# An edge convolution with a scatter-max over 200,000 sorted edges: set-up in another order, one more picked step, a finer last group

## The chip, the cores and the metric

One core of one Trainium2 chip runs the kernel as one launch. The metric is the device time of the launch in microseconds (us), the median of several executions. TensorE (PE) multiplies matrices, VectorE (DVE), ScalarE (ACT) and GpSimd (POOL) work on tiles in on-chip memory, SyncE (SP) issues most of the transfers (DMA).

## The reference

There are N = 6250 nodes with C = 64 features and E = 200,000 edges sorted by their destination. BatchNorm over the nodes, an edge network with a hidden layer of 128, a maximum over the edges of each destination, and a residual LayerNorm:

```python
mean = jnp.mean(x, axis=0); var = jnp.mean(jnp.square(x - mean), axis=0)
xn = (x - mean) * jax.lax.rsqrt(var + BN_EPS) * gamma + beta
xi = xn[dst]; xj = xn[src]
feat = jnp.concatenate([xi, xj - xi], axis=-1)
h = jax.nn.relu(feat @ W1 + b1)
msg = h @ W2 + b2
agg = jax.ops.segment_max(msg, dst, num_segments=N_NODES)
agg = jax.nn.relu(jnp.where(jnp.isfinite(agg), agg, 0.0))
out = _layernorm(x + agg, axis=-1)
```

## The kernel before

**Set-up.** BatchNorm and the first layer are folded into two tables in HBM. The A table holds x·(W1a − W1b) as three bf16 pieces (`a_dram`), the destination's part of the hidden layer; the B table holds x·W1b in f32 (`b_dram`), the source's part. There are TN = 49 tiles of nodes. TensorE transposes x into `xt` (L1062) and the source indices (L1051, L1077, `transpose_src`), VectorE casts these to `src_ix` (L770, L835, `take_src`). The column statistics give `fold_ready`. `table_tiles(g)` (L1086) then computes two units of the A table side by side, four tiles each, into two of four PSUM banks `ps_a`; ScalarE and VectorE split them into pieces (L596, L823, L602, L829), and SP stores them (L377, counted by `a_out`). There are 13 units. The B table follows through the same banks (L1118; copies by ScalarE L620 and VectorE L855 into the staging `b_st`), and SP stores it in 14 transfers (L391, counted by `b_first` and `b_out`). Some of `b_st` lies in the A table's staging slots, so these copies wait for A stores. VectorE then checks whether the edges are in order (L858 to L876) and sets `flag_ready`, which SP, GpSimd and ScalarE wait for; only the branch that it opens in this case ("windowed") is told of here. In it SP loads the first window's rows of the A table (L406, `load_table`), and for the next windows `load_window`: keys (L365), the table's rows (two of L406) and the maximum's resets (L370).

**The loop.** There are 98 windows of destinations and two steps per window, NI = 196 steps of 512 edges on either half of the edge list. A step's hidden layer is a one-hot of the destination times the window's rows of the A table (ScalarE L640, L644; TensorE L1207), plus the source's part, with ScalarE's Relu (L688). The source's part comes in one of three ways. The first NX = 12 gathered steps gather raw rows of x (GpSimd L494, `gather`, 92 issues), which TensorE transposes and multiplies (L1174, L1216). The other gathered steps gather rows of the B table, eight issues each (L511, `gather_wide`), into NXB = 8 slots of `xb`, and TensorE transposes them into the sum (L1197). The PICKED = 28 picked steps gather nothing: one-hots of the source over all 49 node tiles (VectorE L916) select the rows by matmuls (L1138, L1145) in the steps ahead, as many tiles per step as `fill` says, up to 9; L1214 brings them in. Then come the messages (L1182), a running maximum over the sorted edges (VectorE's scan, L988), the turn back (L1188), ScalarE's `take_rows` (L683), VectorE's pick of each destination's last edge (L969) and the sums (L1226). The order of the work on each engine is written out by hand. The first window's rows are held in `ps_acc`, built from the keys (L1167, L627).

**The end of a group.** Windows are normalised in groups of seven: `norm_sum` (from L926, with `add_bias`), `norm_square` on ScalarE (L667), `norm_var`, `norm_std` on ScalarE (L671) and `norm_scale` (L951). The last seven windows are two groups, of five and of two; their rows are written by GpSimd (`scatter`, L526), one issue per window, the last two behind the last group. All other rows go out by SP.

**Order on GpSimd's queue:** `src_ix_ready` of 2, the 92 issues of `gather`, `flag_ready`, `src_ix_ready` of 5, then the wide gathers, the first behind all B stores, the third to the eighth behind the transposes that empty their slots, the others behind L1197 of eight gathered steps before; last the scatters.

## Time and profile before

| | us |
|---|---|
| median of 3 executions | 2441.93 (2441.25 to 2450.03) |
| the profiled execution | 2445.54 |
| its span | 2443.8 |

| engine | busy us in the span | share |
|---|---|---|
| TensorE | 1793.2 | 73% |
| TensorE, weight loads | 936.7 | 38% |
| VectorE | 1291.8 | 53% |
| GpSimd | 1284.1 | 53% |
| ScalarE | 862.2 | 35% |

The rows of the profile give, for an instruction, its start and duration in us from the span's beginning, the engine (PEld is TensorE's loading of weights, SPq the transfers on SP's queue), the line of the kernel, the operation, the tiles written and read with their shapes, how many neighbours are drawn together (x4), and in square brackets how long the engine was idle ahead of it and what ended that: another engine's line, a DMA, "issue" (nothing that the profile shows) or "remote" (a signal with no recorded instruction behind it). TensorE's ends are modelled, not measured. The granted clock of TensorE (PEclk) is told in shares of the full speed of 2.4 GHz.

### The profile page before, as it was taken

The page shows a single profiled execution, that of the slowest core. Times are in us where ns is not written, and L with a number is a line of the kernel's source. Part 1 is how long each engine was busy: PE and PEld are TensorE (multiplying, and loading weights), DVE is VectorE, ACT ScalarE, POOL GpSimd, SP SyncE. Part 2 cuts the span into 40 slices and gives each one's busy share as a digit, 9 for nine tenths or more (in the row PEclk, how much of TensorE's full clock was granted, in tenths as well). Part 3 has the DMA queues.
Part 4 walks back from the last instruction along what each step waited for, and adds up shares of the span by engine and source line. Part 5 has one row for each costly group of instructions (what it writes and reads, how often), then busy time and mean ns, then how long its engine had stood idle before and what let it go on. Part 6 is the DMA issues. An engine that isn't in the chain of part 4 may idle for free.

```text
span 2443.8 us, 31624 instructions
## 1 busy us (share of the span) xinstructions
PE 1793.2 (73%) x12117; PEld 936.7 (38%) x12305; DVE 1291.8 (53%) x2061; ACT 862.2 (35%) x966; POOL 1284.1 (53%) x1356
## 2 busy tenths in 40 slices
PE   2046878777888768787878778777877878777785
PEld 1032444443444434343444334343444434443443
DVE  2044655555565555555555546555555555565563
ACT  1043433333343333333333333333333333343333
POOL 7715245556555565456555565556555565555521
PEclk6557998998899999998889999998899889898997
DMA  4153223233333232333323333233233332333320
GB/s 92 35 174 119 59 83 81 80 85 85 78 89 89 77 95 69 84 80 95 86 70 91 86 87 78 78 90 93 72 88 91 77 95 70 86 90 81 82 65 5
DMA packets 132833, 202.31 MB, mean 83 GB/s; under 512 B 74829, under 2 KB 76938, under 8 KB 132649
## 3 DMA queue, kind: packets, MB, share of 16 engines
q0 software_dynamic: 43440, 85.03, 16.4%
q1 hardware_dynamic: 87946, 115.04, 14.9%
q8 instruction: 97, 1.59, 0.3%
q10 hardware_dynamic: 1294, 0.20, 0.1%
q14 instruction: 56, 0.45, 0.1%
HBM read 189.19 MB, written 12.60 MB: 83 GB/s over the span
## 4 chain that ended last, share of the span: by engine, by line
another core or an unknown queue 39%; PE 31%; ACT 17%; DVE 6%; issue 6%; DMA 0%; ACTq 0%; SPq 0%; POOLq 0%; DVEq 0%; POOL 0%
PE ps_g L1138 10%; PE ps_g L1145 6%; PE ps_mr L1182 5%; ACT hid L688 4%; ACT best L640 4%; ACT best L644 4%; ACT best L683 3%; DVE oh L916 2%; PE ps_h L1197 2%; PE ps_acc L1226 2%; PE ps_mr L1188 2%; PE ps_h L1207 2%; DVE runmax L988 1%; PE ps_h L1214 1%
## 5 line engine op out<-in xcount | busy, mean ns | idle before, releaser
L511 POOL DMA_INDIRECT xb<-b_dram,src_ix x1248 | 1181.9, 947 | 1054.3 <-PE ps_h L1197 409.4
L916 DVE TENSOR_SCALAR oh<-ps_k 128x1024 bf16<-128x1024 bf16 x1372 | 849.3, 678 | 1.0
L1138 PE MATMUL ps_g<-oh,xtab 128*128 128x512 bf16 x2556 | 606.6, 388 | 30.4 <-issue 29.2
L969 DVE TENSOR_TENSOR best<-ps_acc,last_key 128x336 f32<-128x336 f32 x196 | 99.3, 507 | 838.8 <-remote 676.6
L1182 PE MATMUL ps_mr<-hid,w 128*64 128x512 f32 x784 | 270.2, 775 | 362.1 <-ACT best L683 315.8
L683 ACT ACTIVATE best<-ps_mr 128x512 f32<-128x512 f32 x196 | 116.9, 597 | 1112.9 <-remote 828.1
L1138 PEld LDWEIGHTS ps_g<-oh,xtab 128*128 128x128 bf16 x2744 | 258.1, 100 | 372.3 <-issue 101.3
L1145 PE MATMUL ps_g<-oh,xtab 128*64 128x512 bf16 x2744 | 377.2, 416 | 10.1 <-issue 9.3
L988 DVE TENSOR_TENSOR_SCAN runmax<-rb,runmax,ps_mr 128x512 f32<-128x512 bf16 x196 | 249.6, 1274 | 96.0 <-PE ps_mr L1182 61.6
L688 ACT ACTIVATE hid<-ps_h,bias 128x1024 f32<-128x1024 f32 x196 | 217.9, 1112 | 99.4 <-PE ps_h L1207 41.6
L644 ACT ACTIVATE best<-best,ones 126x1024 bf16<-126x1024 bf16 x196 | 225.1, 1148 | 6.4
L1182 PEld LDWEIGHTS ps_mr<-hid,w 128*64 128x64 f32 x784 | 44.2, 154 | 471.8 <-ACT best L683 380.3
L640 ACT ACTIVATE best<-kb,minus_key 126x1024 bf16<-126x1024 bf16 x196 | 224.1, 1144 | 0.0
L1145 PEld LDWEIGHTS ps_g<-oh,xtab 128*64 128x64 bf16 x2744 | 165.7, 122 | 149.5 <-issue 59.7
L1197 PE MATMUL ps_h<-ident,xb 128*128 128x128 f32 x1248 | 178.4, 279 | 44.8 <-issue 44.6
L1226 PEld LDWEIGHTS ps_acc<-best 128*42 128x42 f32 x3136 | 147.9, 145 | 162.5 <-issue 151.2
L1197 PEld LDWEIGHTS ps_h<-ident,xb 128*128 128x128 f32 x1248 | 145.7, 143 | 55.2 <-issue 54.9
L1226 PE MATMUL ps_acc<-best 128*42 128x65 f32 x3136 | 156.2, 255 | 1.6 <-ACT best L683 1.4
L1207 PE MATMUL ps_h<-best,aw 126*128 126x512 bf16 x392 | 126.1, 399 | 14.7 <-issue 13.4
L1188 PE MATMUL ps_mr<-ident,runmax 128*128 128x128 f32 x784 | 122.6, 277 | 12.3 <-DVE runmax L988 7.5
L1188 PEld LDWEIGHTS ps_mr<-ident,runmax 128*128 128x128 f32 x784 | 96.5, 142 | 58.0 <-issue 18.1
L494 POOL DMA_INDIRECT xb<-in_x,src_ix x92 | 89.4, 972 | 30.2 <-issue 27.7
(181 smaller groups left out, 539.1 us busy)
## 6 DMA issues: line engine op xcount, KB each, us to landing
kb<-keys_dram SPq DMA_DIRECT2D x98, 504.0 KB
rb<-reset_dram SPq DMA_DIRECT2D x98, 256.0 KB
xb<-b_dram,src_ix POOLq DMA_INDIRECT x1248
src_t<-in_src SPq DMA_DIRECT2D x56, 256.0 KB
aw<-a_dram SPq DMA_DIRECT2D x196, 31.5 KB
a_dram<-oh SPq DMA_DIRECT2D x6, 672.0 KB, 3.6
xwin<-xp_dram SPq DMA_DIRECT2D x196, 10.5 KB
out<-y SPq DMA_DIRECT2D x182, 10.5 KB
```

Source lines behind the costliest of these rows:

```text
L511: pool.indirect_dma_start(xb[:, u, t, h, :], None, b_dram[:, :], bass.IndirectOffsetOnAxis(ap=src_ix[:, b, q + t, h:h + 1], axis=0))\
L640: act.activation(onehot[:, k % 2, :, :], kb[0:SR, s, :].rearrange("p (h e) -> p h e", h=2)[:, :, i * GE:(i + 1) * GE], ACT.Abs, bias=minus ...
L644: act.activation(onehot[:, k % 2, :, :], onehot[:, k % 2, :, :], ACT.Relu, bias=ones[0:SR, 0:1], scale=-1.0).then_inc(onehot_ready, 1)
L688: act.activation(hid[:, k % 2, :, :], ps_h[:, :, :], ACT.Relu, bias=bias1[:, :]).then_inc(hid_sb, 1)
L916: dve.tensor_scalar(oh[0:PN, n % NOH, :], node_keys_ps, n % TN + 0.5, None, ALU.is_equal).then_inc(oh_ready, 1)
L988: dve.tensor_tensor_scan(runmax[:, (k - 1) % 2, :], rb[:, s, i * GE:(i + 1) * GE], ps_mr[:, :], runmax[:, k % 2, GE - 1:GE], ALU.add, ALU. ...
L1138: last = pe.matmul(ps_g[:, h, :], xtab[0:PN, t, 0:2, :].rearrange("p w c -> p (w c)"), oh[0:PN, n % NOH, h * GE:(h + 1) * GE], start=t == ...
L1145: pe.matmul(ps_g[h * C:(h + 1) * C, h, :], xtab[0:PN, n % TN, 2, :], oh[0:PN, n % NOH, h * GE:(h + 1) * GE], start=False, stop=False)
L1182: last = pe.matmul(ps_mr[h * C:(h + 1) * C, :], w2[:, :], hid[:, j % 2, h, :], start=True, stop=True)
L1188: last = pe.transpose(ps_mr[:, t * P:(t + 1) * P], runmax[:, j % 2, t * P:(t + 1) * P], ident[:, :])
L1197: last = pe.matmul(ps_h[:, h, t * P:(t + 1) * P], xb[:, u, t, h, :], ident[:, :], is_transpose=True, start=t == 0, stop=False)
L1226: last = pe.matmul(ps_acc[h * 64:h * 64 + SL, p * C1:(p + 1) * C1], pick[:, j % 2, t * 2 + h, :], rows[:, j % 2, t * 2 + h, :], start=(i = ...
```

## The change

It has seven parts. (1) NFIRST = 8: only the first eight gathered steps (60 issues) are gathered at the start; the other four of the twelve (32 issues) follow behind the flag and all B stores, directly ahead of the wide gathers. (2) The B table's staging: slots 6, 7, 4, 5 of `xb`, one slot of the A staging and two of `kb`, so that only the fifth copy waits for an A store; SP issues the B stores behind the A stores, `load_table(0)` and `load_window(1)`, waits for them, and goes on with `load_window(2)`; VectorE waits for all of them ahead of its first scan. (3) ScalarE loads the parameters by four transfers instead of eight and the other three later; most of its x pieces come behind the B table. (4) VectorE prepares the destinations' keys, steps and order ahead of the statistics, the flag directly behind the A table. (5) TensorE computes the A table unit by unit (`table_unit`) and does the transposes, bias and order between its first units. (6) PICKED = 29. (7) The last two windows are two groups; the group that ends at step NI − 2 is normalised whole in that step, window NW − 2 in step NI, and its scatter doesn't wait for the last one.

```diff
...
-    PICKED = 28
+    PICKED = 29
...
+    NFIRST = 8
...
-    GROUPS = [(w, w + WB) for w in range(0, LB, WB)] + [(LB, NW - 2), (NW - 2, NW)]
+    GROUPS = [(w, w + WB) for w in range(0, LB, WB)] + [(LB, NW - 2), (NW - 2, NW - 1), (NW - 1, NW)]
...
-        b_st = [xb[:, NX // 2 + g, :, :, :] for g in range(2)] + \
-            [a_slots[:, g, 0:TG * 2 * HID].rearrange("p (t h c) -> p t h c", t=TG, h=2) for g in (3, 0, 1, 2)] + [xb[:, NX // 2, :, :, :]]
+        b_st = [xb[:, u, :, :, :] for u in (NX // 2, NX // 2 + 1, NX // 2 - 2, NX // 2 - 1)] + \
+            [a_slots[:, AS - 1, 0:TG * 2 * HID].rearrange("p (t h c) -> p t h c", t=TG, h=2)] + \
+            [kb[:, u, :].bitcast(f32).rearrange("p (t h c) -> p t h c", t=TG, h=2) for u in (NS - 1, NS - 2)]
...
-            b_table = b_dram.rearrange("(p t) c -> p t c", t=TN)
-            for g in range(AG):
-                t0, t1 = 2 * g * TG, min(TN, 2 * g * TG + 2 * TG)
-                sp.wait_ge(b_even, g + 1)
-                sp.wait_ge(b_odd, min(g + 1, AU - AG))
-                for p0, p1 in ((0, 112), (112, PN)):
-                    sp.dma_start(b_table[p0:p1, t0:t1, :], b_st[g][p0:p1, :, :, :].rearrange("p t h c -> p (t h) c")[:, 0:t1 - t0, :])\
-                        .then_inc(b_first if g == 0 else b_out, 16)
             sp.wait_ge(flag_ready, 1)
             windowed = sp.value_load(in_order[0:1, 0:1], min_val=0, max_val=1)
 
...
                 for s in range(AS):
                     sp.wait_ge(a_out[s], 32 * len(range(s, AG, AS)))
                 load_table(0)
-                for w in range(1, NS):
+                load_window(1)
+                b_table = b_dram.rearrange("(p t) c -> p t c", t=TN)
+                for g in range(AG):
+                    t0, t1 = 2 * g * TG, min(TN, 2 * g * TG + 2 * TG)
+                    sp.wait_ge(b_even, g + 1)
+                    sp.wait_ge(b_odd, min(g + 1, AU - AG))
+                    for p0, p1 in ((0, 112), (112, PN)):
+                        sp.dma_start(b_table[p0:p1, t0:t1, :], b_st[g][p0:p1, :, :, :].rearrange("p t h c -> p (t h) c")[:, 0:t1 - t0, :])\
+                            .then_inc(b_out, 16)
+                sp.wait_ge(b_out, 32 * AG)
+                for w in range(2, NS):
                     load_window(w)
                 load_src(1)
                 xw = 96 * (N // 96)
...
             def gather_wide(i):
                 k = gathered[NX + i]
                 u = wide_slot(i)
-                if i == 0:
-                    pool.wait_ge(b_first, 32)
-                    pool.wait_ge(b_out, 32 * (AG - 1))
...
             pool.wait_ge(src_ix_ready, 2)
-            for g in range(NX):
+            for g in range(NFIRST):
                 gather(g)
             pool.wait_ge(flag_ready, 1)
             windowed = pool.value_load(in_order[0:1, 0:1], min_val=0, max_val=1)
             with pool.If(windowed == 1):
                 pool.wait_ge(src_ix_ready, 5)
+                pool.wait_ge(b_out, 32 * AG)
+                for g in range(NFIRST, NX):
+                    gather(g)
                 for i in range(len(gathered) - NX):
                     gather_wide(i)
 
...
-                pool.wait_ge(y_ready, len(GROUPS))
                 for p in range(WB - 2, WB):
+                    pool.wait_ge(y_ready, len(GROUPS) - WB + p + 1)
                     scatter(p)
...
+            def twice(w, start, inner):
+                return bass.AP(tensor=w.tensor, offset=start, ap=[[0, 2], [inner, C], [1, inner]])
+
+            act.dma_start(w_b[:, :], twice(W1, C * HID, HID)).then_inc(par_in, 16)
+            act.dma_start(w_a[:, :], twice(W1, 0, HID)).then_inc(par_in, 16)
+            act.dma_start(gam[:, :], twice(gamma, 0, 1)).then_inc(par_in, 16)
+            act.dma_start(bet[:, :], twice(beta, 0, 1)).then_inc(par_in, 16)
+            act.sem_inc(g_out, 16)
...
-            for h in range(2):
-                act.dma_start(w_b[h * C:(h + 1) * C, :], W1[C:2 * C, :]).then_inc(par_in, 16)
-                act.dma_start(gam[h * C:(h + 1) * C, :], gamma.rearrange("(c a) -> c a", a=1)).then_inc(par_in, 16)
-                act.dma_start(bet[h * C:(h + 1) * C, :], beta.rearrange("(c a) -> c a", a=1)).then_inc(par_in, 16)
-                act.dma_start(w_a[h * C:(h + 1) * C, :], W1[0:C, :]).then_inc(par_in, 16)
-            act.dma_start(w2[:, :], W2).then_inc(par_in, 16)
-            act.dma_start(b1c[:, :], b1.rearrange("(c a) -> c a", a=1)).then_inc(par_in, 16)
-            act.dma_start(b2b[:, :], b2.rearrange("(a c) -> a c", a=1).to_broadcast([P, C])).then_inc(par_in, 16)
-            act.sem_inc(g_out, 16)
-            act.sem_inc(g_acc_sb, 1)
-            act.sem_inc(g_step, 6)
-
-            act.wait_ge(ones_ready, 2)
-            act.activation(bn[:, 2:3], eps_col[:, :], ACT.Sqrt).then_inc(warm, 1)
...
-            for g in range(4):
-                x_hi_piece(g)
+            act.dma_start(w2[:, :], W2).then_inc(late_in, 16)
+            act.dma_start(b1c[:, :], b1.rearrange("(c a) -> c a", a=1)).then_inc(late_in, 16)
+            act.dma_start(b2b[:, :], b2.rearrange("(a c) -> a c", a=1).to_broadcast([P, C])).then_inc(late_in, 16)
+            x_hi_piece(0)
...
-                act.wait_ge(a_ps, u // 2 + 1)
+                act.wait_ge(a_ps, u + 1)
...
-                if g >= 2:
-                    act.wait_ge(a_out[(AG + g - 2) % AS], 32 * len(range((AG + g - 2) % AS, AG, AS)))
-                if g == AG - 1:
-                    act.wait_ge(b_first, 32)
+                if g == 4:
+                    act.wait_ge(a_out[AS - 1], 32)
...
-            for g in range(4, XG):
+            for g in range(1, XG):
                 x_hi_piece(g)
...
                     if k in ends:
                         norm_square(*ends[k])
+                        if k == NI - 2:
+                            norm_std(*ends[k])
                     if k - 1 in ends:
                         norm_std(*ends[k - 1])
                 take_rows(NI - 3)
-                norm_std(*ends[NI - 2])
                 take_rows(NI - 2)
                 hidden(NI - 1)
+                norm_square(*ends[NI])
+                norm_std(*ends[NI])
                 take_rows(NI - 1)
                 norm_square(*ends[NI + 2])
                 norm_std(*ends[NI + 2])
...
+            dve.wait_ge(dst_in, 96)
+            chain(dve.tensor_scalar(win_key[:, :], dst_r[:, :, 1:2].rearrange("w h a -> w (h a)"), -1.0, None, ALU.add))
+            chain(dve.memset(win_key[0:1, 0:1], -1.0))
+            for h in range(2):
+                dve.tensor_scalar(keys[:, h, :], dst_r[:, h, 1:WE + 1], win_key[:, h:h + 1], None, ALU.subtract).then_inc(keys_ready, 1)
+            dve.tensor_tensor(step[:, :, :], dst_r[:, :, 1:WE + 2], dst_r[:, :, 0:WE + 1], ALU.subtract).then_inc(step_ready, 1)
...
+            dve.sem_inc(firsts_ready, 1)
...
             dve.wait_ge(xt_sb, AG)
...
-            def take_src(n):
-                b0, b1 = SRC_GROUPS[n]
-                dve.wait_ge(src_ps, n + 2)
...
             split_rest(0)
             for u in range(AU):
                 if u + 1 < AU:
                     split_rest(u + 1)
-                if u == 0:
-                    dve.wait_ge(src_in, 32)
-                    dve.tensor_copy(src_f[:, :, 1:NB, :], src_tv[0:SB, :, 1:NB, :]).then_inc(src_f_ready, 1)
                 split_lo(u)
-                if u in (3, 5, 7):
-                    take_src((u - 3) // 2)
-            for g in range(AU - AG):
-                dve.wait_ge(b_ps, g + 1)
-                if g >= 2:
-                    dve.wait_ge(a_out[(AG + g - 2) % AS], 32 * len(range((AG + g - 2) % AS, AG, AS)))
-                dve.tensor_copy(b_st[g][0:PN, 0:TG, 1, :], ps_a[(2 * (AG + g) + 1) % 4][0:PN, :].rearrange("p (t c) -> p t c", c=HID))\
-                    .then_inc(b_odd, 1)
-            dve.wait_ge(bias_ps, 1)
-            dve.tensor_tensor(bias1[:, :], ps_bias, b1c[:, :], ALU.add).then_inc(weights_ready, 1)
-            dve.wait_ge(win_in, 32)
...
+                if u in (1, 3, 5):
+                    take_src((u - 1) // 2)
...
             dve.tensor_scalar(in_order[:, :], order[:, 6:7], 0.0, None, ALU.is_ge).then_inc(flag_ready, 1)
+            for g in range(AU - AG):
+                dve.wait_ge(b_ps, g + 1)
+                if g == 4:
+                    dve.wait_ge(a_out[AS - 1], 32)
+                dve.tensor_copy(b_st[g][0:PN, 0:TG, 1, :], ps_a[(2 * (AG + g) + 1) % 4][0:PN, :].rearrange("p (t c) -> p t c", c=HID))\
+                    .then_inc(b_odd, 1)
+            dve.wait_ge(late_in, 48)
+            dve.wait_ge(bias_ps, 1)
+            dve.tensor_tensor(bias1[:, :], ps_bias, b1c[:, :], ALU.add).then_inc(weights_ready, 1)
...
-                    if k - 1 in ends:
+                    if k - 1 in ends and k < NI - 1:
                         norm_var(*ends[k - 1])
-                    if k - 2 in ends:
+                    if k - 2 in ends and k < NI - 1:
                         norm_scale(*ends[k - 2])
+                    if k == NI:
+                        norm_sum(*ends[NI])
                     if k == 1:
-                        dve.wait_ge(b_out, 32 * (AG - 1))
+                        dve.wait_ge(b_out, 32 * AG)
...
-                    if k in ends:
+                    if k in ends and k != NI:
                         norm_sum(*ends[k])
                     for n in range(n, upto):
                         node_onehot(n)
                     n = upto
+                    if k == NI - 2 or k == NI:
+                        norm_var(*ends[k])
+                        norm_scale(*ends[k])
                 norm_var(*ends[NI + 2])
                 norm_scale(*ends[NI + 2])
...
-            def table_tiles(g):
-                q0, q1 = g * TG, min(TH, g * TG + TG)
-                if g >= 2:
-                    pe.wait_ge(a_lo, 2 * g - 2)
+            def table_unit(u):
+                g, h = divmod(u, 2)
+                q0, q1 = g * TG, min(TH, g * TG + TG) - (1 if h and g == AG - 1 else 0)
+                if u >= 4:
+                    pe.wait_ge(a_lo, u - 3)
                 for q in range(q0, q1):
-                    for h in range(min(2, TN - 2 * q)):
-                        last = pe.matmul(ps_a[(2 * g + h) % 4][0:PN, (q - q0) * HID:(q - q0 + 1) * HID],
-                                         xt[h * C:(h + 1) * C, q * PN:(q + 1) * PN], w_ab[h * C:(h + 1) * C, :], start=True, stop=True)
+                    last = pe.matmul(ps_a[u % 4][0:PN, (q - q0) * HID:(q - q0 + 1) * HID],
+                                     xt[h * C:(h + 1) * C, q * PN:(q + 1) * PN], w_ab[h * C:(h + 1) * C, :], start=True, stop=True)
                 last.then_inc(a_ps, 1)
 
             pe.wait_ge(slot_key_ready, 1)
             pe.wait_ge(fold_ready, 1)
-            table_tiles(0)
+            table_unit(0)
+            table_unit(1)
+            pe.wait_ge(src_f_ready, 2)
+            transpose_src(0)
             pe.wait_ge(fold_ready, 2)
             pe.matmul(ps_bias, w_a[0:C, :], bn[0:C, 5:6], start=True, stop=True).then_inc(bias_ps, 1)
-            for g in range(AG):
-                if g + 1 < AG:
-                    table_tiles(g + 1)
-                if g == 0:
-                    pe.wait_ge(src_f_ready, 2)
-                    transpose_src(0)
-                if g == 1:
-                    pe.wait_ge(src_ix_ready, 2)
-                    transpose_src(1)
-                if g == 4:
+            pe.wait_ge(order_ready, 1)
+            pe.matmul(ps_order, order_col[:, :], ones[0:NW, 0:1], start=True, stop=True).then_inc(order_ps, 1)
+            table_unit(2)
+            pe.wait_ge(src_ix_ready, 2)
+            transpose_src(1)
+            table_unit(3)
+            for u in range(4, AU):
+                table_unit(u)
+                if u == 6:
                     pe.wait_ge(src_ix_ready, 3)
                     transpose_src(2)
             for g in range(AG):
@@ -1118,8 +1129,6 @@
...
```

## Rows read from the trace of the kernel before

**Rows 1.** The page's first line: the span of the profiled execution.
```profile
span 2443.8 us, 31624 instructions
```

**Rows 2.** Sums of waits over the span: us in total, times, longest.
```profile
ACT best L683 <- remote: 828.1, 118, 8.6
...
POOL xb L511 <- PE ps_h L1197: 409.4, 59, 17.9
```

**Rows 3.** Timeline in the loop: start, us, engine, line, tiles, [idle before <- releaser].
```profile
337.35 0.60 PE L1188 MATMUL ps_mr<-ident,runmax 128*128 128x128 f32 x4
...
342.74 0.60 ACT L683 ACTIVATE best<-ps_mr 128x512 f32<-128x512 f32 x1 [7.96 <-remote]
...
343.07 0.94 POOL L511 DMA_INDIRECT xb<-b_dram,src_ix  x1 [2.13 <-remote]
...
354.98 0.94 POOL L511 DMA_INDIRECT xb<-b_dram,src_ix  x1 [2.21 <-PE ps_h L1197]
...
389.75 0.99 POOL L511 DMA_INDIRECT xb<-b_dram,src_ix  x1 [13.32 <-PE ps_h L1197]
```

**Rows 4.** Timeline, POOL: the 60th and the last issue of the first burst.
```profile
80.90 0.94 POOL L494 DMA_INDIRECT xb<-in_x,src_ix  x1 [0.30 <-issue]
...
121.19 0.94 POOL L494 DMA_INDIRECT xb<-in_x,src_ix  x1 [0.30 <-issue]
```

**Rows 5.** Timeline: TensorE's first A units and ScalarE's reading of them.
```profile
43.36 0.55 PE L1086 MATMUL ps_x<-w_ab,best 64*128 64x128 f32 x1 [8.34 <-issue]
...
49.07 0.37 PE L1086 MATMUL ps_g<-w_ab,best 64*128 64x128 f32 x1 [1.53 <-issue]
...
85.50 0.60 ACT L596 ACTIVATE oh<-ps_x 128x512 bf16<-128x512 f32 x1 [41.10 <-remote]
...
131.04 0.60 ACT L596 ACTIVATE oh<-ps_k 128x512 bf16<-128x512 f32 x1 [43.58 <-remote]
```

**Rows 6.** Busy time by stretch; columns stand in its first line.
```profile
core 0: us, PE busy (x) PEld busy (x) DVE busy (x) ACT busy (x) POOL busy (x), PEclk, DMA share, GB/s
...
45.00:85.00 40.00, 2.90 (x23) 2.52 (x20) 0.00 (x0) 0.00 (x0) 30.25 (x33) 0.50 0.17 36
...
180.00:206.00 26.00, 6.81 (x22) 2.31 (x22) 0.00 (x0) 7.64 (x11) 18.08 (x20) 0.52 0.62 194
```

**Rows 7.** Timeline: A table, B table, B stores and GpSimd's second start.
```profile
135.13 0.60 ACT L596 ACTIVATE oh<-ps_x 128x512 bf16<-128x512 f32 x1 [2.03 <-PE ps_mr L1086]
...
153.66 0.28 DVE L829 TENSOR_TENSOR oh<-ps_x,oh 128x128 bf16<-128x128 f32 x1
...
160.82 8.46 SPq L391 DMA_DIRECT2D b_dram<-oh  x8
...
165.29 0.69 DVE L855 COPY oh<-ps_g 128x512 f32<-128x512 f32 x1 [4.94 <-DMA a_dram<-oh]
...
169.38 1.74 SPq L391 DMA_DIRECT2D b_dram<-xb  x2
...
174.16 0.96 POOL L511 DMA_INDIRECT xb<-b_dram,src_ix  x1 [52.02 <-DMA b_dram<-xb]
```

**Rows 8.** Timeline behind the second burst, up to the turn in step 3.
```profile
205.57 0.82 ACT L627 ACTIVATE last_key<-ps_acc 128x392 f32<-128x392 f32 x1 [7.99 <-remote]
...
208.41 1.28 DVE L988 TENSOR_TENSOR_SCAN runmax<-rb,runmax,ps_mr 128x512 f32<-128x512 bf16 x1 [29.51 <-remote]
...
211.98 0.94 POOL L511 DMA_INDIRECT xb<-b_dram,src_ix  x1 [8.12 <-PE ps_x L1174]
...
223.93 0.66 PE L1188 MATMUL ps_mr<-ident,runmax 128*128 128x128 f32 x4
```

**Rows 9.** Timeline, TensorE: picking tiles in steps without a burst.
```profile
371.56 2.13 PE L1145 MATMUL ps_g<-oh,xtab 128*64 128x512 bf16 x18
...
384.33 3.83 PE L1138 MATMUL ps_g<-oh,xtab 128*128 128x512 bf16 x17 [0.16 <-issue]
```

**Rows 10.** Timeline: the last scatter.
```profile
2436.74 1.56 POOL L526 DMA_INDIRECT out<-y,tail_ix  x1 [0.30 <-issue]
```

65 lines of the change are left out of this document (32 added, 33 removed).

## The prediction

> **What bounds the kernel now.** I read the page first, then the sums of waits, then the timeline of one stretch of the loop, then the set-up stretch by stretch. The profiled execution took 2445.54 us, of which the span is 2443.8 [rows 1]; the median of the three runs is 2441.93. So 1.7 us lie outside the span, and the profiled execution is 3.6 above the median. I make the sum against 2445.5 and take 3.6 off at the end.
>
> No engine is busy all the time, and the longest sums of waits belong to ScalarE waiting for a result from TensorE ("remote") and to GpSimd's gathers waiting for a buffer that L1197 frees [rows 2]. The loop shows how the two are tied. GpSimd issues one gather per 1.25 us (0.94 busy and 0.30 between), eight per step. While such a burst runs, TensorE's instructions are shown as started, but their results reach the other engines late: L1188 is recorded at 337.35, and ScalarE's L683, which reads it, starts at 342.74, 1.8 us after the end of the burst's last issue (343.07 less the gap of 2.13). The next burst waits for that step's L1197. So a gathered step costs a burst and a gap: from 343.07 to 354.98, 11.9 us. Only around a picked step is the gap long: 13.32 us at 389.75 [rows 3]; there are 28 of them. The kernel is an alternation of bursts and of TensorE work that mostly waits for them to end.
>
> The set-up is the same in large. The first burst has 92 issues; its 60th ends at 81.84 and its last at 122.13 [rows 4]. The A table's first pair of banks is computed by TensorE from 43.36 on, but ScalarE gets it at 85.50 and the second pair at 131.04; TensorE's recorded starts end with the one at 49.07 [rows 5]. By the code 36 instructions (weight loads counted) lie between those two results: 45.5 us, 1.26 each. From 45 to 85 VectorE and ScalarE do nothing [rows 6]. After the burst the A table runs at its own pace, 4.1 us per pair of units (131.04 to 135.13), and ends at 153.94; the B table follows, with a wait of 4.94 for an A store, and GpSimd starts again at 174.16, 52.02 idle [rows 7]. The second burst, of 24, ends at 203.86 (211.98 less 8.12) and holds TensorE again: from 180 to 206 it records 44 instructions, VectorE gets nothing [rows 6], and the first scan has waited 29.51 us when it starts at 208.41. The third burst (8 issues, the 117th to the 124th) runs from 211.98 to 221.7; step k=3's turn is at 223.93 [rows 8].
>
> **The change, part by part.**
>
> *Gathers split 8 + 4 (and B staging elsewhere).* I follow the end of the 124th issue, 221.7 now, since GpSimd's work is the same on both sides and the loop goes on from there.
>
> First burst: 60 issues end at 81.84 instead of 122.13 [rows 4]. TensorE has by then, from 42 on, at 1.26 each, some 32 instructions done, i.e. units 0 and 1. Of the 88 that precede and include unit 3 (four units of 16, two groups of 8 transposes, bias and order of 4 each) 56 are left. How fast they come is not shown for this length. Lower bound: all at once as soon as the burst is over; at its own pace TensorE needs 4 to 6 us for them (ScalarE waits 2.03 for a pair of units, 32 instructions, at 135.13 [rows 7]), so unit 3 is there at 88. Upper bound: after a lag of 8.9 (131.04 less 122.13) and then 0.36 each, the pace from 205.57 to 208.41, in which the eight of L1182 came [rows 8]: 81.84 + 8.9 + 20 = 111. I take 90: TensorE's own pace behind the lag of the second burst, 1.7 (205.57 less 203.86), as the eight at 0.36 hold four wide matmuls and a semaphore's way, not only narrow ones; it is a choice, 60 issues lying between the two bursts shown. Behind unit 3 stand eight whole units and one of a single tile: 8 x 2.05 + 1 = 17.4, the 2.05 being half of 4.1 [rows 7], at the granted clock of 0.50 (1.2 GHz) that the stretch shows [rows 6]. **End of the A table: 107** (105 to 128) instead of 153.9.
>
> The Trainium skill ("TensorE: Matmul & The Clock Gate", table at the top) gives TensorE a queue of 64 instructions. The trace agrees: 32 + 4 + 28 are recorded up to 49.07, and then nothing starts. By that rule alone the 64 would already stand in the engine and come at once, 88 instead of 90.
>
> From there to the gathers' restart took 20.2 (153.94 to 174.16) [rows 7]. Now the B stores stand on SP's queue behind the last A store, load_table(0) and load_window(1). A stores landed at 165.29, 11.3 behind the table's end, beside B stores that now come later; without these I take 8.5. Then 2 + 4 loads and 14 stores at 0.87 to 1.06 an issue [rows 7], at 0.87: 17.4. Then landing, about 3 (174.16 less 171.12, the end of the last issue). Sum 29 (23 to 36). The copies into the new staging end 10 behind the A table (seven groups at about 1.2 to 2 us each) and no longer wait 4.94; that gain is hidden by SP's queue and I count nothing for it. **b_out at 136.**
>
> Then 64 issues without a pause, 64 x 1.25 = 80, and one ordinary gap of 2.2 [rows 3] ahead of the last eight, whose slots need step 3's transposes: the 124th issue ends at **218, against 221.7: −3.7**. TensorE is held meanwhile, but it has 18 us free between the B table and b_out for hidden layers of steps 0 and 1, and in 80 us of burst another 64 to 80 instructions; step 2 and the turn of step 0 are about 76. So it arrives at step 3 as now. VectorE's new wait for b_out at k=1 stands ahead of the first scan, with the turn of step 0 queued behind it; its scan comes at about 137 instead of 208.41 [rows 8]. Bounds: A end 105 and 25 to b_out gives −11; A end 128 and 31 gives +21.
>
> *Order of small work.* The dst block on VectorE (about 20 operations of 0.15 to 0.75) goes ahead of the xt wait, the flag behind the A table, ScalarE's weights become four loads, three come late; GpSimd and SP read the flag sooner. All of it lies under the first burst, in which the engines are idle from 45 to 85 [rows 6]; I take nothing. Without that cover each microsecond by which the fold is late costs one instruction of the backlog, under 2 us in all; the late loads (b1, W2) are wanted only behind the table. Single A units release a bank sooner, but VectorE and ScalarE set 2.05 per unit [rows 7], and TensorE, which did two units side by side (ScalarE waits 2.03 for them at 135.13), now does them one after the other, at most as long each: nothing, with the bound A end 128 above it.
>
> *29 picked steps.* One gathered step fewer, −11.9 [rows 3]. One long gap more in place of an ordinary one of 2.2: 13.32 less 2.2, +11.1. The 49 further one-hot tiles cost TensorE 2 x 0.225 + 2 x 0.118 = 0.69 us each (3.83 by 17, 2.13 by 18 [rows 9]); most lie under bursts. They count where TensorE sets the pace, in the 29 long gaps, each with 49/190 = 0.26 tiles more: 29 x 0.26 x 0.69 = +5.2. Sum **+4** (−3 if the long gap is worth 9 and no further tile is exposed, +8 if twice as many steps are).
>
> *Tail.* The group that ends at NI−2 is normalised whole in that step: ScalarE's standard deviation goes ahead of take_rows(NI−3), about +0.9; window NW−2 is added ahead of the last pick, +0.4 (estimates by the length of such small operations, below what a scatter costs). At the end one scatter stands behind the last y instead of two: −1.86 (1.56 and 0.30), and one-window operations are a little shorter, −0.6 [rows 10]. Sum **−1** (−2 to +1).
>
> Together −3.7 + 4 − 1 = −0.7, to 2444.8 in the profiled execution's terms and **2441** at the median's.
>
> **The rivals.**
>
> *TensorE passes through the long burst.* Then the 64 gathers lie beside steps at the loop's pace: in 80 us 80/11.9 = 6.7 steps instead of three, of which GpSimd can make use for about three, 36 us: 2405. The Trainium skill (same page, Part 2, the step-by-step) says that TensorE has two independent SBUF read ports, one for the moving operand and one for weights; by it, gathers would not stand in its way, and this time would come out. Against it speak both bursts: 44 instructions in the 26 us from 180 to 206, with nothing for VectorE [rows 6], and 1.26 each in the first [rows 5]. For it: no row shows a burst of over 24 with the steps' own work beside it.
>
> *The set-up turns out later (slower than before).* The place is TensorE's backlog behind the first burst: if it drains at 0.36 each behind a lag of 1.7 to 8.9, unit 3 is there at 104 to 111, the A table ends at 121 to 128, b_out is at 150 to 157 and the 124th issue ends at 232 to 239, +10 to +17; with +4 − 1 on 2441.9: 2455 to 2462, and some more with the outer ends of the picks. It decides from an A table that ends later than about 120 on; at 111 the set-up is even. For it: the eight in 2.84 up to 208.41, and SP's stores that now stand wholly behind the A table, where they ran beside the B copies.
>
> *The change does nothing:* what the first burst loses, the second holds again, and the parts cancel exactly: 2442. It can't be told from the forecast.
>
> **How the numbers follow.** About 0.5% (12 us) can be told from no change. Forecast 2441, with the no-effect case in it, 0.46 (its own range, A end 105 to 118, picks 0 to +8: 2430 to 2454); passing through 0.27 (2395 to 2428); later set-up 0.27 (2455 to 2470). Hence faster 0.29, same 0.44, slower 0.27. The range takes 8 in 10: 2402 to 2466.
>
> **What would show it.** The first burst ends at 82; unit 3's ScalarE read stands near 90 (right), below 87 or above 105 (wrong). The A table ends near 107, GpSimd's restart is near 136, and a burst of 56 or 64 follows with late readers in it; TensorE's turns inside that burst, a step per 12 us, would show the first rival; a restart behind 150 the second. Behind the loop, 29 long gaps, and last a single scatter behind the last y. I am wrong where b_out is not set by SP's queue, or where the burst of 64 leaves TensorE further behind than step 3.

## The result, and the profile after

The change makes the kernel slower: 2474.99 us against 2441.59 before (10 executions each, on one chip), a ratio of 1.0139 with a 95% interval of 1.0111 to 1.0168, so +27 to +41 us. The forecast was 2441 with a range up to 2466; the time lies outside it, on the side of the second rival.

The page of the kernel after, its span and its busy times:

```profile
span 2476.4 us, 32061 instructions
...
PE 1860.0 (75%) x12309; PEld 967.1 (39%) x12497; DVE 1322.6 (53%) x2120; ACT 865.7 (35%) x970; POOL 1277.9 (52%) x1348
```

The span is 32.6 us longer than the one of [rows 1]. TensorE's busy time is 66.8 us more than before (1793.2), which 49 further tiles at 0.69 us explain by half only; what the rest is was not followed up. The sums of waits answer to [rows 2] (ScalarE for TensorE, GpSimd for L1206, the former L1197):

```profile
ACT best L684 <- remote: 822.0, 110, 65.3
...
POOL xb L510 <- PE ps_h L1206: 468.4, 69, 19.5
```

GpSimd's wait for the slots is 59 us longer, 468.4 against 409.4.

The set-up, in the timeline of the kernel after: the first and the last issue of the first burst, TensorE's start of the A table (L1095), ScalarE's reading of units 1, 2 and 3 of it, the table's end (VectorE L858), SP's first load behind it, SP's last B stores, GpSimd's restart. It answers to [rows 4] and [rows 7]:

```profile
7.34 1.13 POOL L496 DMA_INDIRECT xb<-in_x,src_ix  x1 [4.74 <-DVE src_ix L774]
...
34.08 1.40 PE L1095 MATMUL ps_x<-w_ab,best 64*128 64x128 f32 x5 [1.68 <-issue]
...
41.31 0.60 ACT L599 ACTIVATE oh<-ps_mr 128x512 bf16<-128x512 f32 x1 [4.38 <-PE ps_k L1095]
...
63.81 0.60 ACT L599 ACTIVATE oh<-ps_k 128x512 bf16<-128x512 f32 x1 [21.41 <-remote]
...
84.18 0.95 POOL L496 DMA_INDIRECT xb<-in_x,src_ix  x1 [0.30 <-issue]
...
91.12 0.60 ACT L599 ACTIVATE oh<-ps_g 128x512 bf16<-128x512 f32 x1 [26.22 <-remote]
...
106.05 0.28 DVE L858 TENSOR_TENSOR oh<-ps_x,oh 128x128 bf16<-128x128 f32 x1
...
119.27 0.92 SPq L400 DMA_DIRECT2D aw<-a_dram  x2
...
131.25 3.88 SPq L436 DMA_DIRECT2D b_dram<-kb  x4
...
139.67 0.94 POOL L496 DMA_INDIRECT xb<-in_x,src_ix  x1 [54.54 <-DMA b_dram<-kb]
```

The first burst ends at 85.13 (122.13 before), unit 3 is read at 91.12, the A table ends at 106.3 (153.94), GpSimd starts again at 139.67 (174.16). Then the burst of 64, in the timeline of TensorE, ScalarE and GpSimd; it answers to [rows 8]:

```profile
207.66 0.58 PE L1216 MATMUL ps_h<-best,aw 126*128 126x512 bf16 x1 [2.43 <-issue]
...
210.46 0.58 PE L1216 MATMUL ps_h<-best,aw 126*128 126x512 bf16 x1 [2.22 <-issue]
...
213.26 1.01 PE L1225 MATMUL ps_h<-best,w_xs 64*128 64x512 f32 x1 [2.22 <-issue]
...
218.64 0.94 POOL L510 DMA_INDIRECT xb<-b_dram,src_ix  x1 [0.30 <-issue]
...
230.46 0.60 ACT L684 ACTIVATE best<-ps_mr 128x512 f32<-128x512 f32 x1 [65.30 <-remote]
...
240.46 0.60 PE L1197 MATMUL ps_mr<-ident,runmax 128*128 128x128 f32 x4
...
241.77 0.94 POOL L510 DMA_INDIRECT xb<-b_dram,src_ix  x1 [22.18 <-PE ps_x L1183]
```

Inside the burst TensorE starts one matmul in 2.80 us, 1.40 per instruction with the weight load between. The burst ends at 219.58, 2.1 us before the 124th issue of the kernel before (221.7). But ScalarE gets the results of step 3's turn only at 230.46, 10.9 us behind the burst, and the next burst starts at 241.77, behind 22.18 us. In the kernel before, the same burst starts at 233.77, in GpSimd's timeline:

```profile
233.77 0.94 POOL L511 DMA_INDIRECT xb<-b_dram,src_ix  x1 [12.09 <-PE ps_x L1174]
```

From there on the bursts of both kernels lie 7.7 to 9.4 us apart up to 350 us (343.07 there, [rows 3], 350.81 here). So the set-up loses 8 us, and by the end of the last burst the loss is 31 (2389.4 against 2358.4): 23 come in the loop. They lie in the gaps around picked steps: behind 340 us the gaps of over 8 us take 353.9 us in 27 gaps, where they took 316.4 in 26; one gathered step less gives part of that back. The longest one, in the timeline of GpSimd and TensorE:

```profile
1959.38 0.94 POOL L510 DMA_INDIRECT xb<-b_dram,src_ix  x1 [2.38 <-PE ps_h L1206]
...
1960.91 0.39 PE L1154 MATMUL ps_g<-oh,xtab 128*64 128x512 bf16 x2
...
1961.45 0.38 PE L1147 MATMUL ps_g<-oh,xtab 128*128 128x512 bf16 x1 [0.16 <-issue]
...
1962.50 1.04 PE L1206 MATMUL ps_h<-ident,xb 128*128 128x128 f32 x8
...
1978.11 0.95 POOL L510 DMA_INDIRECT xb<-b_dram,src_ix  x1 [0.30 <-issue]
...
1980.90 0.58 PE L1154 MATMUL ps_g<-oh,xtab 128*64 128x512 bf16 x1 [0.81 <-issue]
...
1982.30 1.08 PE L1154 MATMUL ps_g<-oh,xtab 128*64 128x512 bf16 x4 [0.81 <-issue]
...
1998.51 0.94 POOL L510 DMA_INDIRECT xb<-b_dram,src_ix  x1 [19.45 <-PE ps_h L1206]
```

The step that begins here has one tile left to its segment (two L1154, two L1147), so TensorE reaches the next step's L1206 at 1962.50, while the burst still runs; that frees the next slot, and GpSimd issues 16 gathers in a row, to 1979.06. TensorE is held for all 16, until 1982.30, with nine tiles in its queue, and the gap of the picked step is 19.45 us, where the mean of the long gaps is 13.1.

### The profile page after: what moved, and what is told of

Its sections match the earlier page's. It is cut to its first block, busy times and chain, and to the rows that moved or that the text cites. A ratio compares the mean times of both kernels' runs of the same rounds, so it can differ in the third digit from the quotient of the medians.

```text
span 2476.4 us, 32061 instructions
## 1 busy us (share of the span) xinstructions
PE 1860.0 (75%) x12309; PEld 967.1 (39%) x12497; DVE 1322.6 (53%) x2120; ACT 865.7 (35%) x970; POOL 1277.9 (52%) x1348
## 4 chain that ended last, share of the span: by engine, by line
PE 35%; another core or an unknown queue 35%; ACT 15%; issue 7%; DVE 5%; SPq 1%; DMA 1%; POOLq 0%; DVEq 0%
PE ps_g L1147 12%; PE ps_g L1154 7%; PE ps_mr L1191 5%; ACT hid L689 4%; ACT best L641 4%; ACT best L645 3%; DVE oh L920 3%; ACT best L684 2%; PE ps_h L1206 2%; PE ps_acc L1235 2%; PE ps_mr L1197 2%; PE ps_h L1216 2%; PE ps_h L1223 1%; DVE runmax L994 1%
## 5 line engine op out<-in xcount | busy, mean ns | idle before, releaser
L510 POOL DMA_INDIRECT xb<-b_dram,src_ix x1240 | 1174.8, 947 | 1034.9 <-PE ps_h L1206 468.4
L920 DVE TENSOR_SCALAR oh<-ps_k 128x1024 bf16<-128x1024 bf16 x1421 | 878.3, 678 | 1.0
L1147 PE MATMUL ps_g<-oh,xtab 128*128 128x512 bf16 x2654 | 633.7, 389 | 43.0 <-issue 41.3
L1147 PEld LDWEIGHTS ps_g<-oh,xtab 128*128 128x128 bf16 x2842 | 267.7, 100 | 398.0 <-issue 120.4
L1154 PE MATMUL ps_g<-oh,xtab 128*64 128x512 bf16 x2842 | 397.0, 420 | 25.6 <-issue 24.2
L1154 PEld LDWEIGHTS ps_g<-oh,xtab 128*64 128x64 bf16 x2842 | 175.0, 123 | 177.9 <-issue 84.6
L1206 PE MATMUL ps_h<-ident,xb 128*128 128x128 f32 x1240 | 181.6, 279 | 52.9 <-issue 52.4
L1206 PEld LDWEIGHTS ps_h<-ident,xb 128*128 128x128 f32 x1240 | 145.1, 143 | 66.8 <-issue 66.5
L1197 PE MATMUL ps_mr<-ident,runmax 128*128 128x128 f32 x784 | 125.4, 279 | 28.8 <-issue 18.2
L1197 PEld LDWEIGHTS ps_mr<-ident,runmax 128*128 128x128 f32 x784 | 97.1, 143 | 75.1 <-issue 33.4
```

What stands on the lines that cost most here:

```text
L510: pool.indirect_dma_start(xb[:, u, t, h, :], None, b_dram[:, :], bass.IndirectOffsetOnAxis(ap=src_ix[:, b, q + t, h:h + 1], axis=0))\
L920: dve.tensor_scalar(oh[0:PN, n % NOH, :], node_keys_ps, n % TN + 0.5, None, ALU.is_equal).then_inc(oh_ready, 1)
L1147: last = pe.matmul(ps_g[:, h, :], xtab[0:PN, t, 0:2, :].rearrange("p w c -> p (w c)"), oh[0:PN, n % NOH, h * GE:(h + 1) * GE], start=t == ...
L1154: pe.matmul(ps_g[h * C:(h + 1) * C, h, :], xtab[0:PN, n % TN, 2, :], oh[0:PN, n % NOH, h * GE:(h + 1) * GE], start=False, stop=False)
L1197: last = pe.transpose(ps_mr[:, t * P:(t + 1) * P], runmax[:, j % 2, t * P:(t + 1) * P], ident[:, :])
L1206: last = pe.matmul(ps_h[:, h, t * P:(t + 1) * P], xb[:, u, t, h, :], ident[:, :], is_transpose=True, start=t == 0, stop=False)
```

## The experiments

All times are ratios to the kernel before on the same chip, since its median lay between 2424.6 and 2440.5 on the chips used; e1 to e4 ran on one of them.

| run | what it is | ratio (95%) |
|---|---|---|
| e1 | change with 28 picked steps | 1.0033 (1.0011 to 1.0055) |
| e2 | before with 29 picked steps | 1.0112 (1.0078 to 1.0145) |
| e3 | change, second burst cut into eights | 1.0051 (1.0034 to 1.0068) |
| e4 | before with the new last groups | 0.9999 (0.998 to 1.0018) |
| e5 | e3 with 28 picked steps | 0.9947 (0.9926 to 0.9968) |
| e6 | e3 with 27 picked steps | 0.9963 (0.9943 to 0.9984) |
| e7 | before, 29 picked steps of 47 tiles | 1.0089 (1.0059 to 1.0119) |
| e8 | before, 28 picked steps of 51 tiles | 1.0082 (1.0054 to 1.0109) |
| e9 | before, 28, tiles spread evenly | 0.9889 (0.9864 to 0.9914) |
| e10 | before, 29, tiles spread evenly | 0.9931 (0.9906 to 0.9957) |
| e11 | e5 with tiles spread evenly | 0.9825 (0.9799 to 0.985) |
| e12 | e11 with 5 tiles in a picked step | 0.9718 (0.969 to 0.9746) |
| f1 | before with NFIRST = 8 alone | 1.0008 (0.9992 to 1.0023) |

### Which part costs (e1, e2, e4)

e1 is the changed kernel with one line back:

```diff
-    PICKED = 29
+    PICKED = 28
```

> The changed kernel with 28 picked steps instead of 29; everything else of the change stays. The changed kernel took 34 us more than before. Theory: most of that is the 29th picked step, because the long gaps between gather bursts grew from 12.2 to 13.1 us on average and there is one more; by the two traces that part is about 23 us, so this should take 2452 us, 8 to 12 above before. Rival, by the sum of the prediction: a picked step costs 4 us, so 2471 us, and the set-up carries the rest. The count of gaps over 8 us behind 380 us should fall back to 26 and their mean to about 12.2.

Measured: +8 us (2432.16 against 2424.62), as the theory had it. GpSimd waits 389.3 us for L1206 in it, as long as in e4 (391.3), which has the old set-up, 28 picked steps and the same chip. The 29th picked step carries about three quarters of the loss, in this set-up.

e2 is the kernel before with the same line the other way.

> The kernel before with 29 picked steps instead of 28 and nothing else. Theory: 23 us more, 2465. Rival: 4 us more, 2446, and then the picked step only costs together with the other parts of the change.

Measured: +27 us. The picked step costs this without any other part of the change. The loss stands in the long gaps: 360.3 us in 27, where e4, with 28 picked steps on the same chip, has 318.1 in 26. The mean of the short gaps is about the same (2.15 against 2.11). Six bursts of 16 are in its trace, two in e4's and none in that of the kernel before.

e4 puts the tail alone into the kernel before: GROUPS with two groups of one window, and the order of their operations on ScalarE and VectorE as in the change:

```diff
-    ... + [(LB, NW - 2), (NW - 2, NW)]
+    ... + [(LB, NW - 2), (NW - 2, NW - 1), (NW - 1, NW)]
...
-                pool.wait_ge(y_ready, len(GROUPS))
                 for p in range(WB - 2, WB):
+                    pool.wait_ge(y_ready, len(GROUPS) - WB + p + 1)
```

> The kernel before with the last part of the change alone: the last two windows as two groups, the group ending at step NI-2 normalised whole in that step, one scatter behind the last y. By the prediction 1 us less (2440.5). By the two traces the stretch from the end of the last gather burst to the end took 85.4 us before and 87.0 after, so the rival is 1 to 2 us more (2443), though that stretch also holds the 29th picked step's tiles. Both lie below what this measurement can tell from no change; the profile's stretch behind the last burst should tell them apart.

Measured: no difference (−0.2% to +0.2%), so the −1 of the prediction is neither shown nor refuted. The stretch behind the last burst doesn't decide it either: 83.6 us here, 85.4 before, but 85.4 in e1, which has the same tail.

### The burst of 64 (e3, f1, f2)

e3 makes GpSimd wait for TensorE's transposes between the eights:

```diff
                 for g in range(NFIRST, NX):
+                    if g > NFIRST:
+                        pool.wait_ge(x_ps, g - NFIRST + 2)
                     gather(g)
...
+                if i < NX - NFIRST:
+                    pool.wait_ge(x_ps, i + NX - NFIRST + 2)
```

> The changed kernel, but the burst of 64 gathers behind the B table is cut into eights: each eight after the first waits until TensorE has transposed one more step's rows (x_ps). No work is added or left out. Theory: what the set-up loses is that one long burst holds TensorE until 10.9 us after its end, so that it stands at step 3 at 241 us; cut into eights the steps run at the loop's 11.9 us beside them, TensorE reaches step 15 near 320 to 330 us instead of 350, and the kernel takes 20 to 30 us less, 2445 to 2455. Rival 1: the sum of bursts and gaps is the same wherever the waits stand, because TensorE's own work in these early steps (x pieces, picks) sets the pace: 2475, within 5. Rival 2: GpSimd's added waits come on top: over 2480.

Measured: 12 us over before where the change is 33 to 34 over it, so the cut brings about 21. The first issues of its bursts in GpSimd's timeline:

```profile
141.03 0.94 POOL L496 DMA_INDIRECT xb<-in_x,src_ix  x1 [57.83 <-DMA b_dram<-kb]
...
178.27 0.94 POOL L496 DMA_INDIRECT xb<-in_x,src_ix  x1 [7.39 <-PE ps_x L1187]
...
190.94 0.94 POOL L512 DMA_INDIRECT xb<-b_dram,src_ix  x1 [2.99 <-PE ps_x L1187]
...
202.77 0.94 POOL L512 DMA_INDIRECT xb<-b_dram,src_ix  x1 [2.14 <-remote]
...
214.57 0.94 POOL L512 DMA_INDIRECT xb<-b_dram,src_ix  x1 [1.88 <-remote]
...
226.31 0.94 POOL L512 DMA_INDIRECT xb<-b_dram,src_ix  x1 [1.94 <-remote]
...
294.51 0.94 POOL L512 DMA_INDIRECT xb<-b_dram,src_ix  x1 [26.48 <-PE ps_x L1187]
```

After a first pair of bursts the steps go at the loop's 12 us beside the bursts: five gaps of 3 us and less (the fifth at 258.34, behind a burst of 24), where the change has none before 340 us. The wait of 26 us at 294 remains, but earlier (the change has 24.9 of it at 318).

f1 asks whether the other set-up parts are needed for the loss: NFIRST = 8, its wait and the moved gathers, in the kernel before.

> The kernel before with NFIRST = 8 alone: 60 gathers at the start, the other 32 of the first twelve steps behind all B stores, ahead of the wide gathers; old staging, old order, 28 picked steps. The changed kernel with 28 picked steps, which differs from this by staging and order, took 8 us more than before. Theory: the second burst alone carries that loss, so 5 to 20 us more than before, with TensorE's turn in step 3 about 30 us behind the restart plus 80. Rival: the loss comes from staging and order; then this gains 0 to 10 us.

```profile
236.97 0.95 POOL L509 DMA_INDIRECT xb<-b_dram,src_ix  x1 [23.18 <-PE ps_x L1176]
```

Measured: +2 us, not to be told from none, so the theory of 5 to 20 us misses. Its set-up restarts 41 us earlier than before, at 133.0, and then loses all of it in the wait of 23 us behind the burst: the next burst stands at 237.0 (before 233.8, the change 241.8). So the first burst's shortening is taken back by the second; new staging and order make it about 5 us worse than that (by these two starts), not better: f1's restart stands 6.6 us ahead of the change's 139.67.

f2 fetches 16 rows instead of 128 in each of the 64 issues of the second burst (the source part of these steps is then mostly missing):

```diff
-                        pool.indirect_dma_start(xs[:, g, t, h, :], None, x[:, :],
-                                                bass.IndirectOffsetOnAxis(ap=src_ix[:, b, q + t, h:h + 1], axis=0))
+                        r = P if g < NFIRST else 16
+                        pool.indirect_dma_start(xs[0:r, g, t, h, :], None, x[:, :],
+                                                bass.IndirectOffsetOnAxis(ap=src_ix[0:r, b, q + t, h:h + 1], axis=0))
```

> The changed kernel, but each of the 64 gathers of the second burst fetches 16 of its 128 rows (the source rows of these steps are mostly missing). The issues stay 64. If issuing holds TensorE, the burst lasts about 80 us and TensorE's instructions in it still stand 1.40 us apart, and the turn of step 3 stays near 240 us. If the bytes or rows moved hold it, the spacing falls well below 1.40 (an eighth of the rows) or the burst itself becomes short, and step 3's turn comes 20 us earlier or more.

```profile
136.84 0.86 POOL L497 DMA_INDIRECT xb<-in_x,src_ix  x1 [51.47 <-DMA b_dram<-kb]
...
184.51 0.58 PE L1156 MATMUL ps_g<-oh,xtab 128*64 128x512 bf16 x1 [2.21 <-issue]
...
187.31 0.58 PE L1156 MATMUL ps_g<-oh,xtab 128*64 128x512 bf16 x1 [2.21 <-issue]
...
209.13 0.84 POOL L512 DMA_INDIRECT xb<-b_dram,src_ix  x1 [0.30 <-issue]
...
227.69 0.60 ACT L686 ACTIVATE best<-ps_mr 128x512 f32<-128x512 f32 x1 [63.21 <-remote]
```

Measured in one execution: an issue takes 1.15 us instead of 1.25, so the burst ends at 209.97; TensorE's matmuls still stand 2.80 apart, up to 224 us, and ScalarE gets the turn at 227.69, 90.9 us behind the first issue (90.8 in the change). So an eighth of these gathers' bytes leaves the hold as it was. The gathers' queue in the page of the profile after, and then in that of f2 (packets, MB, share):

```profile
q0 software_dynamic: 43184, 84.50, 15.9%
...
q0 software_dynamic: 43184, 81.75, 15.6%
```

The 2.75 MB of the rows left out are gone, but the packets are as many. f2 shows that the hold doesn't go by the bytes moved; whether it goes by the gathers or by their packets it can't tell, as neither number changed. The page "TensorE: Matmul & The Clock Gate" of the Trainium skill (Part 2, the step-by-step) gives TensorE two independent SBUF read ports, one for the moving operand and one for weights. f2 doesn't contradict it, as the data moved make no difference; but the time that the first rival drew from it, that of a TensorE that passes through, is not what the traces show.

### The picked steps (e5 to e10)

e5 and e6 are e3 with PICKED = 28 and 27.

> The changed kernel with the second burst cut into eights and 28 picked steps. If the two losses found so far are separate and add up (the 29th step 1.1% of the time of before, the long burst 0.9%, of a change that costs 1.4%), this takes 0.5 to 0.7% less than before. If the cut only paid because 29 picks left TensorE behind, it takes no less than the change with 28 picks and whole burst, i.e. 0.3% more than before.

> As the run with the cut burst and 28 picked steps, with 27. Theory: what a further picked step costs is TensorE's one-hot tiles per step that no longer fit beside a burst; from 28 to 27 the tiles fall from 7.3 to 7.0 per step, below the steps' room, so the gain ends and the missing pick gives back about its gap: within 5 us of 28. Rival: each pick costs 25 us whatever their number, so 25 us less than with 28.

Measured: 0.5% and 0.4% below before. The two losses add, and e5 beats the kernel before. From 28 to 27 nothing is gained; that is what the theory of e6 said, but its reason, the room beside a burst, is not shown by it.

e7 and e8 separate tiles from picked steps. e7 has 29 picked steps but 47 of their 49 tiles (1363 in all), e8 28 steps with two empty tiles more (1428):

```diff
+    PT = 47            (e8: 51)
-    total = PICKED * TN
+    total = PICKED * PT
```

and PT for TN wherever tiles of picked steps are counted.

> The kernel before with 29 picked steps of 47 node tiles each: the last two of the 49 tiles are left out of each picked step (part of the source rows is missing), so that TensorE and VectorE handle 1363 tiles in all (before 1372, with 29 whole steps 1421). It keeps the 29th long gap. Theory: the 27 us are the 49 further tiles spread over all steps, so this takes as long as before or up to 5 us less. Rival: the cost is the gap itself or where the picks fall in the order of the groups, so it takes 20 to 27 us more, as with 29 whole steps.

> The kernel before with 28 picked steps of 51 node tiles each: two tiles more per picked step that match no node and add nothing, 1428 tiles in all (29 whole steps have 1421, before 1372). No picked step is added. Theory: tiles are what costs, so 25 to 35 us more than before (a gathered step less is missing here, which was worth the 11.9 us that the further long gap took). Rival: the gap costs, the tiles hide: 0 to 5 us more.

Measured: +22 and +20 us, each nearly as dear as 29 whole steps (+27). My theory, that the number of tiles is what costs, falls with e7, and the rival, that the gap is, with e8. I formed another from the gaps: in the kernel before, 9 tiles in the picked step itself go with gaps of 13.1 us on average (12 gaps), 7 with 11.0 (10), and gaps of 16 us and more stand only where the planner leaves 1 or 2 tiles to the end of a segment and then 9, 9, 9 (not in every such place). In e7 the five longest (16.7 to 18.9 us) are such places, in the change the three longest (16.4 to 19.5), in e2 the seven longest (15.1 to 18.5). By the planner's code there are four such places with 28 steps, seven with 29 and eight in e7.

That doesn't explain e8: 51 tiles leave the four places, and one gap of over 16 us, as before. What e8 shares with e2 and e7 is more tiles in the picked steps themselves. By the same code they hold 217 tiles before, 237 in e2 and 232 in e7 and in e8: 20, 15 and 15 more, beside +27, +22 and +20 us. This is a count set beside times, not a test of e8.

e9 and e10 test the filling, on the kernel before: the same tiles, spread evenly over the steps of their segment. The picked steps then hold 7 or 8 tiles each, 196 in all in e9 and 210 in e10, and no place with 1 or 2 is left.

```diff
-    for k in range(NI):
-        if tiles == (len(picked) + 1) * TN:
-            picked.append(k + 1)
-        want = total * max(k - 1, 0) // (NI - REST) - tiles
-        fill.append(max(0, min(want, 9, (len(picked) + 1) * TN - tiles, total - tiles)))
-        tiles += fill[k]
+    for m in range(PICKED):
+        n = (m + 1) * (NI - REST) // PICKED - m * (NI - REST) // PICKED
+        fill += [(t + 1) * TN // n - t * TN // n for t in range(n)]
+        picked.append(len(fill) + 1)
```

> The kernel before, still 28 picked steps and the same 1372 tiles, but each picked step's 49 tiles are spread evenly over the 6 or 7 steps they are given, instead of 7 per step with a remainder of 2 to 8 and then 9, 9, 9. Theory: the long gaps are as long as the tiles in the picked step itself and in the step ahead say (a gap of 10.3 us with 7 tiles in the picked step, 13.4 with 9, 16 to 19.5 after a row of 1 or 2 and then 9, 9, 9), so with 7 or 8 everywhere the mean gap falls from 12.2 to about 11 and the kernel takes about 30 us less, 2410. Rival: the tiles only move to steps in which TensorE spills past the burst as well, and it takes as long as before.

> The kernel before with 29 picked steps and even filling. If the uneven filling is what the 29th step cost, the long gaps of 16 to 19.5 us go and it takes within 10 us of the even kernel with 28 (2410 to 2420), instead of 27 us more as the uneven pair. If the cost lies in 49 more tiles whatever their place, it takes 20 to 27 us more than the even kernel with 28.

Measured: −27 us with 28 and −17 with 29, about as expected. e9 has no burst of 16 and no gap over 15 behind 400 us; but the kernel before has no burst of 16 either and one gap over 15. The gain is in the long gaps as a whole, 284.1 us in 26 against 316.4. Two of its gaps in GpSimd's timeline, in the place of the gap shown above:

```profile
1909.90 0.95 POOL L510 DMA_INDIRECT xb<-b_dram,src_ix  x1 [10.17 <-PE ps_h L1196]
...
1989.04 0.98 POOL L510 DMA_INDIRECT xb<-b_dram,src_ix  x1 [9.95 <-PE ps_h L1196]
```

With even filling the 29th step costs about 10 us instead of 27; that is the number of tiles and gaps, the other 17 were the filling. How much of them is the tiles in the picked steps and how much the places with 1 or 2, these runs don't separate, as both went together.

### A faster kernel (e11, e12)

> The changed kernel with the second burst cut into eights, 28 picked steps and even filling. If the gains add, 0.5% from the cut burst and 1.2% from the even filling: 1.5 to 2% less than before, 2395 to 2405.

> As the run with the cut burst, 28 picked steps and even filling, but only 5 tiles in each picked step, which has no burst to hide them beside, and the other 44 spread over the gathered steps (7 to 9 each). Theory: each tile that leaves the picked step shortens its gap by about 1.5 us, 2.3 tiles by 28 steps: some 90 us at most if the gathered steps take them up without a longer gap; they have room for 8 but spill at 9, so I expect 20 to 50 us less than the even filling. Rival: the gathered steps are as full as they may be and their short gaps of 2.2 us grow instead: no gain, or a loss.

e12 differs from e11 by five tiles in the picked step (the second of its segment) and the other 44 in the gathered ones:

```diff
+        rest = [(t + 1) * (TN - 5) // (n - 1) - t * (TN - 5) // (n - 1) for t in range(n - 1)]
+        fill += rest[:1] + [5] + rest[1:]
```

Measured: −1.75% and −2.8% (2393.33 and 2367.01 against 2436.87). The gains add. Gaps of picked steps in e12, in GpSimd's timeline:

```profile
804.86 0.95 POOL L512 DMA_INDIRECT xb<-b_dram,src_ix  x1 [9.17 <-PE ps_h L1210]
...
885.41 0.95 POOL L512 DMA_INDIRECT xb<-b_dram,src_ix  x1 [9.29 <-PE ps_h L1210]
...
964.36 0.94 POOL L512 DMA_INDIRECT xb<-b_dram,src_ix  x1 [8.98 <-PE ps_h L1210]
```

The mean of its 26 long gaps is 9.3 us, that of e11's 11.1. The mean of the short gaps is about the same (2.29 against 2.25), so the gathered steps take the tiles up. The picked steps hold 135 tiles instead of 196, and 26 us for 61 tiles is less per tile than between e9 and the kernel before (27 for 21).

## Why the prediction was wrong

*First burst and A table.* Right in size: unit 3 at 90 and the table's end at 107 forecast, 91.12 and 106.3 measured. The way there was not the one forecast, so that is in part luck. The sum had units 0 and 1 done by the burst's end and 56 instructions left. In the change units 1 and 2 are read inside the burst, at 41.31 and 63.81, as TensorE began the table 9 us earlier (34.08 against 43.36 [rows 5]), which the sum had put at nothing; only unit 3 came behind the burst. In f1, with the old order, units 0 to 3 are read together from 86.84 to 90.78, so the earlier start bought nothing. (The trace of before has 68 TensorE instructions up to 49.07, not the 64 that the prediction counts: both units of the second pair are there whole, 32 and not 28.) The backlog behind 60 issues did not drain slowly, so the second rival's place (a slow drain there) was not where the loss arose, though its sign was.

*B stores on SP's queue.* 29 us forecast from the A table's end to the restart, 33.3 measured: SP began its loads 13 us behind the table instead of 8.5.

*The 124th issue.* Forecast 218, measured 219.6: the restart was 3.7 late, and the gap of 2.2 ahead of the last eight is not there.

*"So it arrives at step 3 as now."* This step failed. I let TensorE go on when the issues end. In the traces it goes on when about 1.4 us per issue have passed since the burst's start: the burst of 64 held it to 230.5, and the next eight had to wait for it. The set-up came out at +8 instead of −3.7. The sum was made on the wrong queue: GpSimd's issues were early, but the wait that ended last was TensorE's.

*29 picked steps, +4.* This step failed too, and by more: +27 alone (e2), 23 in the change's trace. The term that was mis-sized is the 5.2 for further tiles beside the long gaps. I spread the 49 tiles evenly over all steps (0.26 each), which puts 7.5 more into the 29 gaps. The planner puts 20 more into the picked steps themselves, 237 instead of 217, because of its cap at 9 and its segments' ends, which make rows of 1, 9, 9, 9. A step with hardly a tile can also let GpSimd run two bursts together, which holds TensorE twice as long just ahead of the step that has no burst to hide beside. e9 and e10 show that the filling is the cause of 17 of the 27 us; which part of it costs how much stays open, and so does what e8's two tiles per step cost by themselves.

*The tail.* −1 forecast, no difference measured, and none could be told.

*The rivals.* TensorE doesn't pass through a long burst: 2.80 us per matmul. The slower case came near in size for the set-up (+10 to +17 forecast, +8 measured) by another mechanism, and did not hold the picked step's price.

## What to carry to other kernels

A queue that issues early is worth only what its consumer can take: follow what the last wait is, not the engine whose work moved. Where one engine's bursts hold another, keep them short and let the consumer's progress release each, and put work that can't be hidden, here the tiles of a step without a burst, elsewhere. A planner's rounding is a part of the price of one unit more: read the schedule that it gives, not the mean.

## What the runs showed of the hardware

A burst of indirect gathers holds TensorE back: in the bursts below, the first result of it that is read behind the burst's end comes 1.31 to 1.45 us per gather after the burst's first issue. It isn't held from the first issue on: in the burst of 60 ScalarE still got a result at 41.31, 34 us in, and in the burst of 64 its idle time of 65.30 ahead of 230.46 begins 25.5 us in. Two rows of the kernel before that stand for its bursts of 92 and of 8:

```profile
5.02 1.13 POOL L494 DMA_INDIRECT xb<-in_x,src_ix  x1 [2.42 <-DVE src_ix L770]
...
354.65 0.60 ACT L683 ACTIVATE best<-ps_mr 128x512 f32<-128x512 f32 x1 [8.09 <-remote]
```

| burst | first issue | TensorE's result read | us per gather |
|---|---|---|---|
| 92, before | 5.02 | 131.04 [rows 5] | 1.37 |
| 60, after | 7.34 | 91.12 | 1.40 |
| 24, before | 174.16 [rows 7] | 205.57 [rows 8] | 1.31 |
| 8, before | 343.07 [rows 3] | 354.65 | 1.45 |
| 64, after | 139.67 | 230.46 | 1.42 |
| 16, after | 1959.38 | 1982.30 (TensorE back to back) | 1.43 |
| 64 of 16 rows, f2 | 136.84 | 227.69 | 1.42 |

An issue takes 1.25 us, so a long burst ends well ahead of its hold (10.9 us with 64, 1.7 with 24, 1.9 with 8). The hold isn't TensorE's alone: SP's 14 transfers of xwin, in the timeline of SP's queue in the kernel after, lie in the burst of 64,

```profile
164.06 54.77 SPq L413 DMA_DIRECT2D xwin<-xp_dram  x14
```

and took 54.8 us, in f2 the same. In the kernel before, the first seven of them stand ahead of the burst that begins at 211.98 and the other seven beside it, a burst of 8 only:

```profile
207.95 3.48 SPq L419 DMA_DIRECT2D xwin<-xp_dram  x7
...
213.37 7.32 SPq L419 DMA_DIRECT2D xwin<-xp_dram  x7
```

That is 0.5 us for each without a burst and 3.9 in the burst of 64. What it is that the gathers and the other engines' instructions share was not tried further and stays open; f2 only excludes the bytes that are moved.
